# Five sum buffers and three result buffers in the node stage, and GpSimd in place of VectorE for mean and variance

## The chip, the cores and the metric

The kernel runs on one core of a Trainium2 chip. The metric is the device time of one execution in microseconds (us). Three runs of the kernel before gave 3214.12, 3215.41 and 3225.42 us; their median is 3215.41 us. VectorE is called DVE in the rows, ScalarE ACT, GpSimd POOL, TensorE PE, SyncE SP; ACTq and SPq are the queues on which ScalarE and SyncE issue transfers.

## What is computed

The kernel is one layer of a graph network with a residual and a layer norm. There are 50000 nodes with 160 features each and 25000 edges. Messages of the edges are summed into their nodes; then a small linear part and the residual are added, and each node's 160 values are normalised. Cut to what matters:

```
msgs = merge(m0 + d0, m1 + d1)                          # one row of 160 per edge
agg  = segment_sum(msgs, row, num_segments=N)
u0, u1   = tp(x0, x1, a0, a1, wu000, wu011, wu101, wu110)   # bilinear in x and agg
ud0, ud1 = lin(x0, x1, lu0, lu1)
y = x + (x + merge(u0 + ud0, u1 + ud1))
out = (y - mean(y)) / sqrt(var(y) + 1e-5)               # over each node's 160 values
```

## The kernel before

The kernel has two parts. The **edge part** walks over 49 tiles of 512 edges, computes what each edge brings to its node and scatters it by an indirect DMA into a table `acc` in device memory (50176 rows of 160). It takes the first 2939 of 3205.5 us, and the change touches nothing in it apart from one memset.

The **node stage** follows, since it reads `acc` only when the last scatter has landed. It walks over 49 tiles of 1024 nodes (`TN`; `NT` = 49); a tile is 128 partitions of `JN` = 8 nodes with 160 values, 640 KB. All engines are written out by hand in program order, each with its own loop over the tiles, and meet at semaphores. For tile n, in the order in which it passes through:

- **SyncE** loads the tile's rows of `acc` into the sum buffer `ya[n % NB]` (`acc_load`, L359, loop at L374 to L380). There are `NB` = 4 of them. The load of tile n waits for `n_norm`, that is until ScalarE has normalised tile n - 4 out of the same buffer. Behind each such load, on the same queue, SyncE issues the two loads of `x` for a later tile (`x_loads`, L352 and L353, 512 and 128 KB). There are 21 slots for `x` (`NXS`), 21 tiles are loaded ahead of the node stage, and so the first 28 turns of the loop that wait for a tile also issue loads of `x`; the last 17 `acc` loads go alone.
- **TensorE** multiplies the tile's `x` by the weights into one of two groups of PSUM banks (`node_lin`, L1056).
- **VectorE** adds PSUM to the `acc` rows in `ya` (L838, L840), takes the statistics of each of the 8 nodes (`bn_stats`, L844, x8), then the reciprocal of the standard deviation of the tile *before* (`node_inv`, L859), and then turns this tile's statistics into mean and variance (`bn_aggr`, L853, x8, into `mv`).
- **ScalarE** takes the square root (`node_sd`, L742) when `mv` is there. Its order is: root of tile n + 1, then normalisation of tile n.
- **GpSimd** (`node_scale`, L546) refines the reciprocal by one Newton step and forms a scale `rs` and a bias `nb` per node: seven operations on 128x8 values, most behind a semaphore wait on the one before.
- **ScalarE** normalises (`node_norm`, L750, x8) from `ya` into the result buffer `yo[n % NB]`, of which there are four as well, and issues the store to `out` on its own queue (L758). Before it writes into a result buffer it waits for the store of tile n - 4 out of it.

`bn_stats` leaves six numbers per node: count, mean and sum of squared deviations, once for the even and once for the odd half of the values. 

Of the kernel before, what the change touches and what calls it, by code (L numbers as in the profile page):

```python
# [5 lines left out]
N, E, F0, F1, C = 50000, 25000, 64, 32, 160  # L6
P = 128
# [6 lines left out]
JN = 8  # L14
JQ = 4
TN = P * JN
NT = -(-N // TN)
NB = 4
ROWS = NT * TN
ZSTEP = 7  # L20
EPS = 1e-5
# [96 lines left out]
def build(nc, x, xT, xQ, idx, srcT, attr, wm, w000, w110, wt, wl, c_sel, c_eyeb, c_eye, c_fold, c_place, c_sum,  # L118
          c_earlier, c_dump, out):
    f32, b16, i32 = mybir.dt.float32, mybir.dt.bfloat16, mybir.dt.int32  # L120
    ALU, ACT, AX = mybir.AluOpType, mybir.ActivationFunctionType, mybir.AxisListType
    ctx = ExitStack()
    with ctx:
        def sb(name, shape, dt=f32):
            return ctx.enter_context(nc.sbuf_tensor(name, shape, dt))

        def sem(name):
            return ctx.enter_context(nc.semaphore(name))
# [12 lines left out]
        zeros = sb("zeros", [P, 1, 2 * C])  # L141
# [28 lines left out]
        flat_arena = arena[:, :, :].rearrange("p n e -> p (n e)")  # L170
# [9 lines left out]
        dup = sb("dup", [P, J])  # L180
        first_of = sb("first_of", [P, J])
        one = sb("one", [P, 1])
        eps = sb("eps", [P, 1])
        sidx = sb("sidx", [P, J], i32)

        ya, yo = (flat_arena[:, o * NB * JN * C:(o + 1) * NB * JN * C].rearrange("p (b f) -> p b f", b=NB) for o in (0, 1))
        XW = TN + TN // JQ
        free = 2 * NB * JN * C
        small = flat_arena[:, free:free + 15 * NB * JN]
        free += 15 * NB * JN  # L190
        stats, mv, ve, sd, r0, hv, rs, nb, h2 = (
            small[:, o * NB * JN:(o + w) * NB * JN].rearrange("p (b j w) -> p b j w", b=NB, w=w)
            for o, w in ((0, 6), (6, 2), (8, 1), (9, 1), (10, 1), (11, 1), (12, 1), (13, 1), (14, 1)))
        ve, sd, r0, hv, rs, nb, h2 = (a[:, :, :, 0] for a in (ve, sd, r0, hv, rs, nb, h2))
        spare_rx = [RX[:, par, :, :].rearrange("p n e -> p (n e)") for par in range(2)]
        early = [front[:, n * XW:(n + 1) * XW] for n in range(5)]
        early += [spare_rx[1][:, n * XW:(n + 1) * XW] for n in range(2)]
# [16 lines left out]
        msg_weights_ready, weights_ready = sem("msg_weights_ready"), sem("weights_ready")  # L214
        wl_ready = sem("wl_ready")
        idx_cur, attr_cur = sem("idx_cur"), sem("attr_cur")
        parted, parted_v = sem("parted"), sem("parted_v")
        xj_in, xi_in = sem("xj_in"), sem("xi_in")
        hx_done, rx_done, mx_done, lx_done = sem("hx_done"), sem("rx_done"), sem("mx_done"), sem("lx_done")
        feat_pool, feat_copy = sem("feat_pool"), sem("feat_copy")  # L220
# [15 lines left out]
        nx_in = [sem(f"nx_in{b}") for b in range(NXS)]  # L236
        na_in = [sem(f"na_in{b}") for b in range(NB)]
        n_lin = sem("n_lin")
        n_sum = sem("n_sum")
        n_stats, n_aggr, n_mv, n_sd = sem("n_stats"), sem("n_aggr"), sem("n_mv"), sem("n_sd")  # L240
        n_inv, n_step, n_rs = sem("n_inv"), sem("n_step"), sem("n_rs")
        n_norm = sem("n_norm")
        n_out = [sem(f"n_out{b}") for b in range(NB)]

        NCONST = 8 * 16
        srcT_rows = srcT.rearrange("(t j) p -> t j p", j=J)
# [25 lines left out]
        def _(sp):  # L272
# [77 lines left out]
            def x_loads(n):  # L350
                slot = xslots[n % NXS]
                sp.dma_start(slot[:, 0:TN], xT[0:128, n * TN:(n + 1) * TN]).then_inc(nx_in[n % NXS], 16)  # L352
                sp.dma_start(slot[:, TN:XW], xQ[:, n * (TN // JQ):(n + 1) * (TN // JQ)]).then_inc(nx_in[n % NXS], 16)  # L353
# [20 lines left out]
            for n in range(NT):  # L374
# [3 lines left out]
                if n >= NB and NXS + n - NB < NT:  # L378
                    sp.wait_ge(n_lin, n - NB + 1)
                    x_loads(NXS + n - NB)  # L380
            for b in range(NB):
                sp.wait_ge(n_out[b], 16 * ((NT - b + NB - 1) // NB))

        @block.gpsimd
        def _(pool):
# [56 lines left out]
            def scatter(b, j, pos, first=False):  # L442
                pool.wait_ge(aux_evac, pos.after(f"ud{j // 2}"))
                pool.wait_ge(sidx_made, b + 1)
                pool.wait_ge(acc_zeroed, 16 * NT)
                if not (first and j == 0):
                    pool.wait_ge(scattered, b * 64 + 16 * j)
                pool.sem_inc(parted, 1)
                pool.indirect_dma_start(acc, bass.IndirectOffsetOnAxis(ap=sidx[:, j:j + 1], axis=0), UL[:, j, :], None,  # L449
                                        compute_op=ALU.add).then_inc(scattered, 16)  # L450
# [92 lines left out]
            for j in range(J):  # L543
                scatter(TILES - 1, j, tail)

            def node_scale(n):  # L546

                b = n % NB
                pool.wait_ge(n_aggr, n + 1)
                pool.tensor_scalar(ve[:, b, :], mv[:, b, :, 1], 1.0, EPS, ALU.mult, ALU.add).then_inc(n_mv, 1)  # L550
                pool.wait_ge(n_inv, n + 1)
                pool.tensor_tensor(hv[:, b, :], r0[:, b, :], r0[:, b, :], ALU.mult).then_inc(n_step, 1)
                pool.wait_ge(n_step, n * 4 + 1)
                pool.wait_ge(n_mv, n + 1)
                pool.tensor_tensor(h2[:, b, :], hv[:, b, :], ve[:, b, :], ALU.mult).then_inc(n_step, 1)
                pool.wait_ge(n_step, n * 4 + 2)
                pool.tensor_scalar(hv[:, b, :], h2[:, b, :], 0.5, -1.5, ALU.mult, ALU.add).then_inc(n_step, 1)
                pool.wait_ge(n_step, n * 4 + 3)
                pool.tensor_tensor(h2[:, b, :], r0[:, b, :], hv[:, b, :], ALU.mult).then_inc(n_step, 1)
                pool.wait_ge(n_step, n * 4 + 4)  # L560
                pool.tensor_tensor(nb[:, b, :], mv[:, b, :, 0], h2[:, b, :], ALU.mult)
                pool.tensor_scalar(rs[:, b, :], h2[:, b, :], -1.0, 0.0, ALU.mult, ALU.add).then_inc(n_rs, 1)  # L562

            for n in range(NT):
                node_scale(n)

        @block.scalar
        def _(act):
# [170 lines left out]
            def node_sd(n):  # L739
                b = n % NB  # L740
                act.wait_ge(n_aggr, n + 1)
                act.activation(sd[:, b, :], mv[:, b, :, 1], ACT.Sqrt, bias=eps[:, 0:1]).then_inc(n_sd, 1)  # L742

            def node_norm(n):
                b = n % NB
                act.wait_ge(n_rs, n + 1)
                if n >= NB:
                    act.wait_ge(n_out[b], n // NB * 16)
                for j in range(JN):
                    last = act.activation(yo[:, b, j * C:(j + 1) * C], ya[:, b, j * C:(j + 1) * C], ACT.Identity,  # L750
                                          bias=nb[:, b, j:j + 1], scale=rs[:, b, j:j + 1])
                last.then_inc(n_norm, 1)
                act.wait_ge(n_norm, n + 1)
                row = n * TN
                if n == NT - 1:
                    act.wait_ge(n_out[(n - 1) % NB], 16 * ((n - 1) // NB + 1))
                    row = N - TN
                act.dma_start(out[row:row + TN, :].rearrange("(p j) c -> p (j c)", p=P), yo[:, b, :]  # L758
                              ).then_inc(n_out[b], 16)

            node_sd(0)
            for n in range(NT):
                if n + 1 < NT:
                    node_sd(n + 1)
                node_norm(n)
# [3 lines left out]
        def _(dve):  # L769
# [44 lines left out]
            dve.memset(zeros[:, :, :], 0.0).then_inc(zeros_made, 1)  # L814
            dve.memset(XI[:, :, 0:FRONT_PAD], 0.0).then_inc(pads_made, 1)
            dve.memset(SX[:, :, :, :], 0.0).then_inc(pads_made, 1)
            dve.memset(eps[:, :], EPS)
            dve.memset(one[:, :], 1.0).then_inc(pads_made, 1)
            dve.wait_ge(tables_in, 32)
            dve.wait_ge(consts_in, NCONST)  # L820
# [11 lines left out]
            def node_stats(n):  # L832
                b = n % NB
                dve.wait_ge(n_lin, n + 1)
                dve.wait_ge(na_in[b], (n // NB + 1) * 16)
                y = ya[:, b, :].rearrange("p (j c) -> p j c", j=JN)
                lin = quads[n % 2]
                dve.tensor_tensor(y[:, :, 0:128], lin[:, 0:2, :].rearrange("p q (j c) -> p (q j) c", c=128),  # L838
                                  y[:, :, 0:128], ALU.add).then_inc(n_sum, 1)
                dve.tensor_tensor(y[:, :, 128:C], lin[:, 2, 0:JN * 32].rearrange("p (j c) -> p j c", c=32),  # L840
                                  y[:, :, 128:C], ALU.add).then_inc(n_sum, 1)
                dve.wait_ge(n_sum, n * 2 + 2)
                for j in range(JN):
                    last = dve.bn_stats(stats[:, b, j, :], ya[:, b, j * C:(j + 1) * C])  # L844
                last.then_inc(n_stats, 1)
                if n:
                    node_inv(n - 1)
                dve.wait_ge(n_stats, n + 1)
                if n >= NB:
                    dve.wait_ge(n_rs, n - NB + 1)  # L850
                dve.sem_inc(parted_v, 1)
                for j in range(JN):
                    last = dve.bn_aggr(mv[:, b, j, :], stats[:, b, j, :])  # L853
                last.then_inc(n_aggr, 1)

            def node_inv(n):
                b = n % NB
                dve.wait_ge(n_sd, n + 1)
                dve.reciprocal(r0[:, b, :], sd[:, b, :]).then_inc(n_inv, 1)  # L859

            for n in range(NT):
                node_stats(n)
# [280 lines left out]
```

## Time and profile of the kernel before

| what | us |
|---|---|
| median of three runs | 3215.41 |
| the profiled execution's own time | 3207.29 |
| its span | 3205.5 |
| edge part, until the first `acc` load of the node stage | 2939.57 |
| node stage, from there to the end | 265.9 |
| store of tile 0 issued | 2956.35 |
| store of tile 48 issued (the last) | 3202.11 |
| busy in the whole span: PE, DVE, ACT, POOL | 2836.3, 2831.7, 1118.9, 2484.7 |

The busy times of the whole span say little here, as nearly all of them lie in the edge part. What the change touches is read from the last 266 us alone: from the windows of that stretch, from the waits in it and from the timeline of single tiles. The store of a tile is issued within 0.03 us of the end of its normalisation, so the ACTq rows of L758 date each tile.

### The profile page before, as it was taken

The numbers are of one execution on the slowest core, as the hardware profiler recorded it, in microseconds if no ns is written. First come the engines' busy times: TensorE is split into PE (matmuls) and PEld (weight loads), VectorE is DVE, ScalarE is ACT, GpSimd is POOL, SyncE is SP. The second block draws the span as 40 slices with busy tenths as digits, with TensorE's granted clock in tenths as the row PEclk, the third lists the DMA queues.
The fourth block names the chain that finished last, engine by engine and source line by source line (L and its number), as shares of the span: only waits on it lengthen the run. The fifth ranks groups of instructions, "written<-read, shape, count | busy, mean of one in ns | idle before, by whom it ended". The sixth has DMA issues, their size and how long they took to land.

```text
span 3205.5 us, 56292 instructions
## 1 busy us (share of the span) xinstructions
PE 2836.3 (88%) x19845; PEld 1064.4 (33%) x19845; DVE 2831.7 (88%) x2310; ACT 1118.9 (35%) x2757; POOL 2484.7 (78%) x1866
## 2 busy tenths in 40 slices
PE   4859999999999999999999999999999999995664
PEld 1213333333333333333333333333333333333554
DVE  3849999999998999999899999999989999994777
ACT  2313333333333333333333333323333333322667
POOL 5648888888888888888888888888888888873222
PEclk9979999999999999999999999999999999997887
DMA  9978889889898898888888889888888888986997
GB/s 299 326 204 190 194 179 200 194 182 200 185 195 186 190 201 189 195 190 192 191 183 194 190 193 199 189 186 195 188 196 183 192 192 181 202 188 242 382 337 252
DMA packets 191153, 668.76 MB, mean 209 GB/s; under 512 B 32896, under 2 KB 96384, under 8 KB 140800
## 3 DMA queue, kind: packets, MB, share of 16 engines
q1 hardware_dynamic: 136720, 586.66, 76.2%
q0 software_dynamic: 47040, 48.21, 8.5%
q10 hardware_dynamic: 7344, 33.30, 2.6%
q8 instruction: 23, 0.38, 0.0%
q14 instruction: 26, 0.21, 0.0%
HBM read 523.53 MB, written 86.70 MB: 190 GB/s over the span
## 4 chain that ended last, share of the span: by engine, by line
issue 27%; POOL 25%; PE 24%; DMA 17%; DVE 4%; ACT 2%; SPq 1%; POOLq 1%; ACTq 0%; DVEq 0%
DMA acc<-UL,sidx 8%; DMA front<-x_dram,icur 7%; POOL arena L468 7%; PE banks L901 6%; PE banks L923 5%; PE banks L886 4%; POOL front L406 4%; POOL front L404 4%; DVE arena L799 3%; POOL acc L449 2%; PE banks L982 2%; PE banks L985 2%; POOL arena L458 2%; ACT ST L613 1%; PE banks L879 1%
## 5 line engine op out<-in xcount | busy, mean ns | idle before, releaser
L799 DVE TENSOR_TENSOR arena<-banks,RX 128x3072 f32<-128x3072 f32 x392 | 1312.6, 3348 | 14.5 <-DMA RX<-RX 14.5
L790 DVE TENSOR_TENSOR arena<-banks,RX 128x1024 f32<-128x1024 f32 x588 | 716.8, 1219 | 253.0 <-PE banks L879 193.3
L923 PE MATMUL banks<-arena,sum 128*32 128x512 f32 x4704 | 759.9, 604 | 32.4 <-POOL arena L470 32.0
L901 PE MATMUL banks<-arena,weights 128*32 128x512 f32 x6272 | 759.8, 602 | 0.0
L776 DVE TENSOR_TENSOR arena<-banks,arena 128x2048 f32<-128x2048 f32 (+1 forms) x392 | 685.8, 1749 | 10.3 <-DMA arena<-xs 5.8
L929 PE MATMUL banks<-arena,weights 128*32 128x512 f32 x1176 | 554.8, 594 | 0.0
L458 POOL TENSOR_TENSOR arena<-RX,arena 128x1024 f32<-128x1024 f32 x196 | 491.3, 2517 | 19.6 <-DMA arena<-xs 18.9
L468 POOL TENSOR_TENSOR arena<-arena 128x1024 f32<-128x1024 f32 x196 | 467.9, 2387 | 24.3 <-DVE arena L790 22.5
L470 POOL TENSOR_TENSOR arena<-arena 128x1024 f32<-128x1024 f32 x196 | 464.7, 2371 | 15.4
L449 POOL DMA_INDIRECT acc<-UL,sidx x196 | 316.7, 1616 | 195.4 <-DMA acc<-UL,sidx 128.4
L886 PE MATMUL banks<-RX,weights 64*128 64x512 f32 x784 | 444.7, 648 | 22.2 <-DVE arena L799 21.7
L887 PE MATMUL banks<-XT,weights 64*128 64x512 f32 x784 | 444.8, 648 | 0.0
L923 PEld LDWEIGHTS banks<-arena,sum 128*32 128x32 f32 x4704 | 189.6, 111 | 511.1 <-issue 509.9
L613 ACT ACTIVATE front<-banks 128x512 f32<-128x512 f32 (+1 forms) x245 | 145.8, 596 | 566.0 <-PE banks L967 564.2
L901 PEld LDWEIGHTS banks<-arena,weights 128*32 128x32 f32 x6272 | 164.5, 109 | 345.2 <-issue 338.0
L404 POOL DMA_INDIRECT front<-x_dram,icur x196 | 194.4, 992 | 93.5 <-issue 49.3
L879 PE MATMUL banks<-ST,sel 32*128 32x512 bf16 x1176 | 230.1, 388 | 21.2 <-DVE arena L790 19.7
L619 ACT ACTIVATE RX<-banks 32x512 f32<-32x512 f32 x294 | 173.0, 589 | 204.5 <-PE banks L971 110.1
L406 POOL DMA_INDIRECT front<-x_dram,icur x196 | 188.6, 962 | 59.8 <-issue 59.8
L613 ACT ACTIVATE UL<-banks 128x320 f32<-128x320 f32 x196 | 85.8, 438 | 372.0 <-DMA acc<-UL,sidx 137.4
L967 PE MATMUL banks<-eye,front 128*128 128x128 f32 (+1 forms) x980 | 161.6, 289 | 26.1 <-ACT RX L619 24.1
L750 ACT ACTIVATE arena<-arena 128x160 f32<-128x160 f32 x392 | 166.6, 507 | 22.1 <-POOL arena L562 21.3
(92 smaller groups left out, 3041.8 us busy)
## 6 DMA issues: line engine op xcount, KB each, us to landing
arena<-xs SPq DMA_DIRECT2D x784, 512.0 KB, 6.4
RX<-RX SPq DMA_DIRECT2D x288, 192.0 KB, 8.1
acc<-zeros SPq DMA_DIRECT2D x49, 640.0 KB, 11.3
arena<-acc SPq DMA_DIRECT2D x49, 640.0 KB, 6.6
out_dram<-arena ACTq DMA_DIRECT2D x49, 640.0 KB, 6.6
rows<-srcT_dram SPq DMA_DIRECT2D x49, 256.0 KB, 7.2
arena<-xT_dram SPq DMA_DIRECT2D x18, 512.0 KB, 6.7
front<-xT_dram SPq DMA_DIRECT2D x15, 512.0 KB, 7.8
```

Of the source, the lines that this page charges most:

```text
L449: pool.indirect_dma_start(acc, bass.IndirectOffsetOnAxis(ap=sidx[:, j:j + 1], axis=0), UL[:, j, :], None, compute_op=ALU.add).then_inc(sca ...
L458: pool.tensor_tensor(half, RX[:, par, 0:1, :].to_broadcast((128, 2, T)), half, ALU.mult).then_inc(ps_made, 1)
L468: pool.tensor_tensor(q, part[:, :, 0, :], part[:, :, 1, :], ALU.add).then_inc(q_half, 1)
L470: pool.tensor_tensor(q, q, part[:, :, 2, :], ALU.add).then_inc(q_made, 1)
L776: dve.tensor_tensor(PA[:, b, 0:n, :], a0_bank[:, :, 0:T].to_broadcast((128, n, T)), PA[:, b, 0:n, :], ALU.mult).then_inc(pa_made, 1)
L790: dve.tensor_tensor(out, p_banks[:, :, 0:T], by, ALU.mult).then_inc(p_made, 1)
L799: dve.tensor_tensor(ZZ[:, h, :, :].rearrange("p (n k) e -> p n k e", n=2), z_banks[:, :, 0:T].rearrange("p n (k e) -> p n k e", k=1) .to_b ...
L886: pe.matmul(z_banks[:, 0, 0:T], WT[0:64, s, :], RX[0:64, par, 0, :], start=True, stop=True)
L887: pe.matmul(z_banks[:, 1, 0:T], WT[64:128, s, :], XT[64:128, par, :], start=True, stop=True).then_inc(z_filled, 1)
L901: last = pe.matmul(acc0[32 * q:32 * q + 32, 0:T], W000[:, 4 * s + i, o:o + 32], PA[:, s % 4, i, :], start=(s == 0 and half == 0), stop=False)
L923: last = pe.matmul(acc1[32 * k:32 * k + 32, 0:T], sum4[:, 28 - 4 * s:60 - 4 * s], ZZ[:, s % 2, 3 * n + k, :], start=(s == 0 and n == 0), s ...
L929: last = pe.matmul((acc1, acc0)[n][96:128, 0:T], W110[:, c, 32 * n:32 * n + 32], QB[:, (c // 2) % 2, c % 2, :], start=(c == 0 and n == 0), ...
```

## The change

- Five sum buffers `ya` in place of four (`NB`), and three result buffers `yo` in place of four (`NY`); together eight as before. The load of tile n into `ya` now waits for the normalisation of tile n - 5, and the loads of `x` shift by one turn of the loop with it, so that the same `x` load stands behind the end of the same normalisation as before. Normalisation n waits for the store of tile n - 3.
- VectorE's eight `bn_aggr` of each tile are gone, with two waits before them. GpSimd does their work in a new function `node_aggr`: eight operations on 128x8 values that join the even and odd halves of the `bn_stats` numbers into `mean` and `ve` (variance plus epsilon). They take the place of one operation of `node_scale` that formed `ve`. GpSimd's order is now: `node_aggr` of tile n + 1, then `node_scale` of tile n.
- ScalarE takes the root of `ve` with a bias of zero, where it took that of the variance with a bias of epsilon.

```diff
-NB = 4
+NB = 5
+NY = 3
...
-            for b in range(NB):
-                sp.wait_ge(n_out[b], 16 * ((NT - b + NB - 1) // NB))
+            for b in range(NY):
+                sp.wait_ge(n_out[b], 16 * ((NT - b + NY - 1) // NY))
...
+            def node_aggr(n):
+
+                b = n % NB
+                even, odd = stats[:, b, :, 0:3], stats[:, b, :, 3:6]
+                pool.wait_ge(n_stats, n + 1)
+                pool.tensor_tensor(apart_by[:, b, :], even[:, :, 1], odd[:, :, 1], ALU.subtract).then_inc(n_part, 1)
+                pool.tensor_tensor(within[:, b, :], even[:, :, 2], odd[:, :, 2], ALU.add).then_inc(n_part, 1)
+                pool.tensor_tensor(twice[:, b, :], even[:, :, 1], odd[:, :, 1], ALU.add).then_inc(n_part, 1)
+                pool.wait_ge(n_part, n * 6 + 1)
+                pool.tensor_tensor(between[:, b, :], apart_by[:, b, :], apart_by[:, b, :], ALU.mult).then_inc(n_part, 1)
+                pool.wait_ge(n_part, n * 6 + 3)
+                pool.tensor_scalar(mean[:, b, :], twice[:, b, :], 0.5, 0.0, ALU.mult, ALU.add)
+                pool.tensor_scalar(within[:, b, :], within[:, b, :], 1.0 / C, EPS, ALU.mult, ALU.add).then_inc(n_part, 1)
+                pool.wait_ge(n_part, n * 6 + 4)
+                pool.tensor_scalar(between[:, b, :], between[:, b, :], 0.25, 0.0, ALU.mult, ALU.add).then_inc(n_part, 1)
+                pool.wait_ge(n_part, n * 6 + 6)
+                pool.tensor_tensor(ve[:, b, :], within[:, b, :], between[:, b, :], ALU.add).then_inc(n_aggr, 1)
+
             def node_scale(n):
...
                 pool.wait_ge(n_aggr, n + 1)
-                pool.tensor_scalar(ve[:, b, :], mv[:, b, :, 1], 1.0, EPS, ALU.mult, ALU.add).then_inc(n_mv, 1)
                 pool.wait_ge(n_inv, n + 1)
...
-                pool.tensor_tensor(nb[:, b, :], mv[:, b, :, 0], h2[:, b, :], ALU.mult)
+                pool.tensor_tensor(nb[:, b, :], mean[:, b, :], h2[:, b, :], ALU.mult)
...
+            node_aggr(0)
             for n in range(NT):
+                if n + 1 < NT:
+                    node_aggr(n + 1)
                 node_scale(n)
...
-                act.activation(sd[:, b, :], mv[:, b, :, 1], ACT.Sqrt, bias=eps[:, 0:1]).then_inc(n_sd, 1)
+                act.activation(sd[:, b, :], ve[:, b, :], ACT.Sqrt, bias=zeros[:, 0, 0:1]).then_inc(n_sd, 1)
...
-                b = n % NB
+                b, o = n % NB, n % NY
                 act.wait_ge(n_rs, n + 1)
-                if n >= NB:
-                    act.wait_ge(n_out[b], n // NB * 16)
+                if n >= NY:
+                    act.wait_ge(n_out[o], n // NY * 16)
...
                 if n:
                     node_inv(n - 1)
-                dve.wait_ge(n_stats, n + 1)
-                if n >= NB:
-                    dve.wait_ge(n_rs, n - NB + 1)
-                dve.sem_inc(parted_v, 1)
-                for j in range(JN):
-                    last = dve.bn_aggr(mv[:, b, j, :], stats[:, b, j, :])
-                last.then_inc(n_aggr, 1)
```

GpSimd in the node stage, one tile of it, before (a row is a line of the code, the operation, what it writes and reads, and the semaphores that it waits for):

```order
L550 TENSOR_SCALAR arena<-arena 128x8 [waits n_aggr]
L552 TENSOR_TENSOR arena<-arena 128x8 [waits n_inv]
L555 TENSOR_TENSOR arena<-arena 128x8 [waits n_mv,n_step]
L557 TENSOR_SCALAR arena<-arena 128x8 [waits n_step]
L559 TENSOR_TENSOR arena<-arena 128x8 [waits n_step]
L561 TENSOR_TENSOR arena<-arena 128x8 [waits n_step]
L562 TENSOR_SCALAR arena<-arena 128x8
```

GpSimd at the same place after, first the part of tile n + 1, up to the first operation for tile n (L569):

```order
L551 TENSOR_TENSOR arena<-arena 128x8 [waits n_stats]
L552 TENSOR_TENSOR arena<-arena 128x8
L553 TENSOR_TENSOR arena<-arena 128x8
L555 TENSOR_TENSOR arena<-arena 128x8 [waits n_part]
L557 TENSOR_SCALAR arena<-arena 128x8 [waits n_part]
L558 TENSOR_SCALAR arena<-arena 128x8
L560 TENSOR_SCALAR arena<-arena 128x8 [waits n_part]
L562 TENSOR_TENSOR arena<-arena 128x8 [waits n_part]
L569 TENSOR_TENSOR arena<-arena 128x8 [waits n_inv,n_aggr]
```

Behind L569 the five other operations of `node_scale` follow as before: 14 operations per tile in place of seven, and the eight of the next tile stand ahead of the six of this one.

VectorE in the node stage, one tile before, in which L859 belongs to the tile ahead:

```order
L838 TENSOR_TENSOR arena<-banks,arena 128x8x128
L840 TENSOR_TENSOR arena<-banks,arena 128x8x32
L844 BN_STATS arena<-arena 128x6 x8
L859 RECIPROCAL arena<-arena 128x8
L853 BN_AGGR arena<-arena 128x2 x8
```

and after, where the next tile's sum (L856 is L838 of before) follows on the reciprocal:

```order
L856 TENSOR_TENSOR arena<-banks,arena 128x8x128
L858 TENSOR_TENSOR arena<-banks,arena 128x8x32
L862 BN_STATS arena<-arena 128x6 x8
L870 RECIPROCAL arena<-arena 128x8
L856 TENSOR_TENSOR arena<-banks,arena 128x8x128
```

Nothing stands in the place of L853.

## Rows read from the trace of the kernel before

**Rows 1.** Windows: us, busy per engine (instructions), PE clock, DMA share, GB/s.

```profile
2939.57:2957.00 17.43, 8.93 (x60) 8.36 (x60) 13.11 (x57) 4.21 (x11) 2.66 (x14) 0.75 0.39 150
2957.00:3100.00 143.00, 84.95 (x528) 79.46 (x529) 111.96 (x504) 99.70 (x243) 35.58 (x184) 0.83 0.99 371
2980.00:2990.00 10.00, 6.29 (x40) 5.81 (x40) 8.15 (x38) 8.10 (x21) 2.71 (x14) 0.83 1.02 397
3110.00:3190.00 80.00, 50.04 (x311) 46.65 (x310) 68.19 (x314) 59.65 (x146) 22.45 (x116) 0.82 0.80 272
```

**Rows 2.** Waits between 2956 and 3105 us: us in total, times, longest.

```profile
ACT arena L742 <- DVE arena L853: 31.2, 26, 3.4
DVE arena L838 <- DMA arena<-acc: 27.9, 25, 3.0
```

**Rows 3.** Waits between 3105 and 3206 us.

```profile
ACT arena L742 <- DVE arena L853: 14.0, 17, 2.1
DVE arena L838 <- DMA arena<-acc: 10.4, 12, 2.0
```

**Rows 4.** DMA issues, 2957 to 3100 us: count, KB, median us to landing.

```profile
arena<-acc SPq DMA_DIRECT2D x27, 640.0 KB, 7.6
out_dram<-arena ACTq DMA_DIRECT2D x27, 640.0 KB, 7.5
```

**Rows 5.** DMA issues, 3110 to 3190 us.

```profile
out_dram<-arena ACTq DMA_DIRECT2D x17, 640.0 KB, 5.9
arena<-acc SPq DMA_DIRECT2D x16, 640.0 KB, 5.7
```

**Rows 6.** Timeline of one tile's way, second stretch: start us, us, engine, line.

```profile
3156.01 1.23 DVE L838 TENSOR_TENSOR arena<-banks,arena 128x1024 f32<-128x1024 f32 x1 [0.97 <-DMA arena<-acc]
...
3157.60 1.91 DVE L844 BATCH_NORM_STATS2 arena<-arena 128x6 f32<-128x160 f32 x8
...
3159.43 0.18 DVE L859 RECIPROCAL arena<-arena 128x8 f32<-128x8 f32 x1
3159.70 0.64 DVE L853 BATCH_NORM_AGGREGATE arena<-arena 128x2 f32<-128x6 f32 x8
3159.70 0.20 POOL L552 TENSOR_TENSOR arena<-arena 128x8 f32<-128x8 f32 x1 [3.53 <-DVE arena L859]
...
3160.99 0.20 POOL L562 TENSOR_SCALAR arena<-arena 128x8 f32<-128x8 f32 x1
3161.23 3.40 ACT L750 ACTIVATE arena<-arena 128x160 f32<-128x160 f32 x8 [0.55 <-POOL arena L562]
3161.27 0.20 POOL L550 TENSOR_SCALAR arena<-arena 128x8 f32<-128x8 f32 x1
...
3164.65 0.36 ACTq L758 DMA_DIRECT2D out_dram<-arena  x1
```

**Rows 7.** Groups of GpSimd's operations in the node stage: busy us, mean ns.

```profile
L561 POOL TENSOR_TENSOR arena<-arena 128x8 f32<-128x8 f32 x49 | 9.9, 202 | 3.8
L562 POOL TENSOR_SCALAR arena<-arena 128x8 f32<-128x8 f32 x49 | 9.6, 196 | 0.0
```

**Rows 8.** Timeline of ScalarE, the first two tiles of the node stage.

```profile
2952.93 3.40 ACT L750 ACTIVATE arena<-arena 128x160 f32<-128x160 f32 x8 [0.59 <-POOL arena L562]
2956.35 0.39 ACTq L758 DMA_DIRECT2D out_dram<-arena  x1
...
2957.10 3.40 ACT L750 ACTIVATE arena<-arena 128x160 f32<-128x160 f32 x8
```

**Rows 9.** Timeline of ScalarE's queue: the stores of tiles 31, 47 and 48.

```profile
3121.51 0.36 ACTq L758 DMA_DIRECT2D out_dram<-arena  x1
...
3198.24 0.34 ACTq L758 DMA_DIRECT2D out_dram<-arena  x1
3202.11 0.34 ACTq L758 DMA_DIRECT2D out_dram<-arena  x1
```

**Rows 10.** All 49 stores of L758, from issue to landing.

```profile
DMA to landing us min/median/max: 2.9/6.6/9.1
```

More of the change, by code:

```diff
@@ L182, in build @@
         one = sb("one", [P, 1])
-        eps = sb("eps", [P, 1])
         sidx = sb("sidx", [P, J], i32)
-        ya, yo = (flat_arena[:, o * NB * JN * C:(o + 1) * NB * JN * C].rearrange("p (b f) -> p b f", b=NB) for o in (0, 1))
+        ya = flat_arena[:, 0:NB * JN * C].rearrange("p (b f) -> p b f", b=NB)
         XW = TN + TN // JQ
[L188 to L194, printed above, removed]
+        free = (NB + NY) * JN * C
+        yo = flat_arena[:, NB * JN * C:free].rearrange("p (b f) -> p b f", b=NY)
+        small = flat_arena[:, free:free + 18 * NB * JN]
+        free += 18 * NB * JN
+        stats = small[:, 0:6 * NB * JN].rearrange("p (b j w) -> p b j w", b=NB, w=6)
+        mean, twice, apart_by, within, between, ve, sd, r0, hv, rs, nb, h2 = (
+            small[:, o * NB * JN:(o + 1) * NB * JN].rearrange("p (b j) -> p b j", b=NB) for o in range(6, 18))
         spare_rx = [RX[:, par, :, :].rearrange("p n e -> p (n e)") for par in range(2)]
@@ L216, in build @@
         idx_cur, attr_cur = sem("idx_cur"), sem("attr_cur")
-        parted, parted_v = sem("parted"), sem("parted_v")
+        parted = sem("parted")
         xj_in, xi_in = sem("xj_in"), sem("xi_in")
@@ L239, in build @@
         n_sum = sem("n_sum")
-        n_stats, n_aggr, n_mv, n_sd = sem("n_stats"), sem("n_aggr"), sem("n_mv"), sem("n_sd")
+        n_stats, n_aggr, n_part, n_sd = sem("n_stats"), sem("n_aggr"), sem("n_part"), sem("n_sd")
         n_inv, n_step, n_rs = sem("n_inv"), sem("n_step"), sem("n_rs")
         n_norm = sem("n_norm")
-        n_out = [sem(f"n_out{b}") for b in range(NB)]
+        n_out = [sem(f"n_out{b}") for b in range(NY)]
         NCONST = 8 * 16
@@ L553, in node_scale @@
                 pool.wait_ge(n_step, n * 4 + 1)
-                pool.wait_ge(n_mv, n + 1)
                 pool.tensor_tensor(h2[:, b, :], hv[:, b, :], ve[:, b, :], ALU.mult).then_inc(n_step, 1)
@@ L741, in node_sd @@
                 act.wait_ge(n_aggr, n + 1)
-                act.activation(sd[:, b, :], mv[:, b, :, 1], ACT.Sqrt, bias=eps[:, 0:1]).then_inc(n_sd, 1)
+                act.activation(sd[:, b, :], ve[:, b, :], ACT.Sqrt, bias=zeros[:, 0, 0:1]).then_inc(n_sd, 1)
             def node_norm(n):
-                b = n % NB
+                b, o = n % NB, n % NY
                 act.wait_ge(n_rs, n + 1)
-                if n >= NB:
-                    act.wait_ge(n_out[b], n // NB * 16)
+                if n >= NY:
+                    act.wait_ge(n_out[o], n // NY * 16)
                 for j in range(JN):
-                    last = act.activation(yo[:, b, j * C:(j + 1) * C], ya[:, b, j * C:(j + 1) * C], ACT.Identity,
+                    last = act.activation(yo[:, o, j * C:(j + 1) * C], ya[:, b, j * C:(j + 1) * C], ACT.Identity,
                                           bias=nb[:, b, j:j + 1], scale=rs[:, b, j:j + 1])
@@ L755, in node_norm @@
                 if n == NT - 1:
-                    act.wait_ge(n_out[(n - 1) % NB], 16 * ((n - 1) // NB + 1))
+                    act.wait_ge(n_out[(n - 1) % NY], 16 * ((n - 1) // NY + 1))
                     row = N - TN
-                act.dma_start(out[row:row + TN, :].rearrange("(p j) c -> p (j c)", p=P), yo[:, b, :]
-                              ).then_inc(n_out[b], 16)
+                act.dma_start(out[row:row + TN, :].rearrange("(p j) c -> p (j c)", p=P), yo[:, o, :]
+                              ).then_inc(n_out[o], 16)
             node_sd(0)
@@ L816, in _ @@
             dve.memset(SX[:, :, :, :], 0.0).then_inc(pads_made, 1)
-            dve.memset(eps[:, :], EPS)
             dve.memset(one[:, :], 1.0).then_inc(pads_made, 1)
```

## The prediction

> **What bounds the kernel now.** The page's slices come first: only the last three and a third belong to the node stage, so the whole change plays in 266 of 3205.5 us, and a tenth of the stage is worth 0.8% of the kernel. The windows then split that stage in three [rows 1]. In the first 17 us the first four tiles run and the DMA engines are busy for 0.39 of the time. From 2957 to 3100 us, while loads of x go out beside the loads of acc and the stores, the DMA engines are busy 0.99 of the time at 371 GB/s: this **first stretch** is bound by bytes. From 3110 to 3190 us, with the loads of x over, the share is 0.80 at 272 GB/s and no engine is full (DVE 68 of 80 us, ACT 60): this **second stretch** waits on latency. The waits name the same thing in both: DVE's sum waits for the load of acc, and ACT waits for DVE behind it [rows 2, 3]. The load itself waits for a free sum buffer, so the question is how long one buffer goes round.
>
> That round is read from one tile [rows 6] and the landing times [rows 5]. From the end of a tile's bn_stats to the normalisation of the tile ahead of it: 3159.51 to 3161.23, 1.72 us. Normalisation and issue of the next load: 3161.23 to 3164.65, 3.42 us. Landing of that load: 5.7 us. Sum and statistics: 3156.01 to 3159.51, 3.50 us. Together 14.34 us. Since the normalisation follows the statistics of the tile *behind* it, the round with four buffers takes three tile periods: 14.34 / 3 = 4.78 us. The stores of tiles 31 and 48 lie 80.60 us apart over 17 periods, 4.74 each [rows 9]. The round explains the second stretch.
>
> **The change part by part.** *bn_aggr off VectorE.* The eight take 0.64 us per tile, and the next sum could start where L853 starts, 3.69 us after the last [rows 6]. DVE's floor per tile falls to 3.7 us. As DVE waits in both stretches, this alone gives nothing.
>
> *node_aggr on GpSimd, ahead of node_scale.* An operation costs 0.20 us [rows 7]; what counts is from one start to the next: about 0.28 where a wait stands between (3160.99 to 3161.27) and, as an estimate, 0.17 where none does, because L552 to L562, five steps with four waits, take 1.29 [rows 6]. The eight have three steps without a wait and four with one: 0.51 + 1.12 + 0.20 = 1.83 us to the end of the last, and 1.91 to the first of node_scale. GpSimd starts 0.1 us behind the statistics; before, node_scale began 0.19 behind them. So normalisation comes about 1.8 us later after the statistics: 1.72 becomes 3.52. GpSimd's own load is 1.91 + 1.57 = 3.5 us per tile, below the period. Here the move costs, not gains. The reciprocal's wait on the root is covered: its root was taken a tile earlier.
>
> *Five sum buffers.* The round becomes 3.52 + 3.42 + 5.7 + 3.50 = 16.14 us over four periods: 4.04 us. That is below what ScalarE needs: with everything ready, normalisation follows on normalisation in 4.17 us (2952.93 to 2957.10 [rows 8]; root, eight activations, wait, store issue). So ScalarE becomes the bound of the second stretch, at 4.17. The slack in the round is 0.5 us over four tiles, and landings scatter by about that, so I take 4.25 and keep 4.17 and 4.5 as ends.
>
> *Three result buffers.* Normalisation waits for the third store back. At 4.17 us per tile that one was issued 3 x 4.17 - 3.42 = 9.1 us earlier; stores land in 5.9 us there [rows 5], at most in 9.1 [rows 10]. In the first stretch, at 5.2 us per tile, 12.2 us stand against 7.5 [rows 4]. I cost it at nothing; if landings rose above 9.1 it would show at once.
>
> *First stretch.* The DMA engines stay the bound, so I count bytes. What paces tile 31 is the load of acc for tile 32, the last one that stands behind loads of x. Between the store of tile 0 and its landing, 85 transfers of 0.655 MB (640 KB) move now: 29 loads of acc, 28 of x, 28 stores. With a buffer more it stands ahead of one load of x and one store fewer, and one load of acc more has gone out in the idle 17 us at the start: 82 transfers. Three transfers, 1.97 MB, at 371 GB/s are 5.3 us. Idle DMA time, 0.01 of 143 us, may go too: 1.4 us at most. Against it: the first normalisation starts later by 1.8 less the 0.64 of the first bn_aggr, 1.2 us, and the longer way from statistics to normalisation costs 1.8 at the end. Tile 31's store leaves 5.3 + 0.7 - 1.2 - 1.8 = 3.0 us earlier (2.3 to 3.7).
>
> *Second stretch.* From the store of tile 31 to that of tile 48, 80.6 us now. After: 16 periods of 4.25 and a last one of 3.87 without a root (3198.24 to 3202.11 [rows 9]), 71.9 us: 8.7 us less. By 4.17 it is 10.0, by 4.5 it is 4.7. The store of tile 48 then lands as now.
>
> **Sum:** 3.0 + 8.7 = 11.7 us (7 to 13.7). From the profiled execution's 3207.3 us this gives 3195.6; that execution lies 8.1 us under the median of the runs, 3215.4, and against this median the forecast is 3204 us, 0.36% faster. A measurement can tell about 0.5%, 16 us, from no change.
>
> **The rivals.** *More buffers bring more bytes per second.* If the first stretch is held by loads that come too late, a deeper queue raises its rate. For it: ten microseconds in it ran at 397 GB/s [rows 1]. Against it: the share is 0.99 already. At 397 the 82 transfers (53.7 MB) take 135.3 us in place of 144.8 at 371: 9.5 us more, 21 in all, 3194 us. The Trainium skill bears on this ("DMA: Bandwidth & Descriptors", Specifications): it puts the limit from HBM per core at about 358 GB/s and the fabric's ceiling at 435. By the first there would be nothing to gain in this stretch; the trace's 371 GB/s over 143 us does not agree with it, being above, so that limit does not lower this rival's chance.
>
> *DMA keeps the second stretch too.* If a higher pace lengthens the landings, the round gives nothing back. It would need a landing of 4 x 4.78 - 10.44 = 8.7 us in place of 5.7. For it: a share of 0.80. Against it: load and store are issued within the same moment already, and 272 GB/s lie far under 371. Then only the first stretch's 3 us are left: 3212 us. The same time comes out if the hand-overs on GpSimd eat the buffer, at 3.0 us per tile over what I have.
>
> *GpSimd becomes the bound: slower.* Ten of its 14 operations start behind a wait, and now they run beside bn_stats, next to which the trace shows none of them. If GpSimd had to wait out an instruction of bn_stats each time (1.91 / 8 = 0.24 us [rows 6]), a step of 0.25 would become 0.49, a tile 14 x 0.49 = 6.9 us, and the 48 periods from the first store to the last 331 in place of 245.8 us: 3300 us. It decides from 4.78 us per tile in the second stretch, a step of 0.34. Against it: beside VectorE's sums and bn_aggr the operations of 128x8 hold 196 to 202 ns on average over all 49 tiles [rows 7], and node_aggr starts when the statistics are done, so that it overlaps them only late. The Trainium skill ("SBUF — State Buffer", SBUF: two separate sides) says that GpSimd shares a port pair with those VectorE operations that run in a two-port mode or have two SBUF inputs, and that the loser waits out the whole instruction; the sums here read PSUM and SBUF, and no run here shows a lock. By that rule the price would be the one above, if bn_stats were such an operation.
>
> **How the numbers follow.** Forecast, 7 to 14 us faster: 0.62. Higher byte rate, 14 to 25 faster: 0.16. DMA keeps both, 0 to 7 faster: 0.16. GpSimd bound: 0.06. The range from 3193 to 3212 takes in the first two and part of the third, and leaves out the slower end. Faster by over 0.5%: most of the second and a share of the first by the scatter of runs (the three shown spread over 11 us): 0.25. Slower by over 0.5%: 0.05. Within: 0.70.
>
> **What would show it.** In the profile of the changed kernel: ScalarE's normalisations 4.2 to 4.3 us apart between 3110 and 3185 us and DVE's wait for acc there nearly gone (10.4 us now [rows 3]); L856 following 3.7 us on L856 at the start; GpSimd from statistics to scale in 3.4 us; the first normalisation near 2954.1; the store of tile 31 near 3118.5 and that of tile 48 near 3190; acc landing near 10 us in the first stretch, as the load queues earlier for the same bytes, with a rate near 371 GB/s. Wrong would be: periods near 4.8 with ScalarE waiting for GpSimd (L769 behind L578) or for stores of out; GpSimd's steps over 0.34 us; a first stretch well over 380 GB/s.

## The result and the profile after

The changed kernel took 3186.58 us in the median of six runs, 33.7 us less than the 3220.3 us of the kernel before in the same comparison: a ratio of 0.9894 with a 95% interval of 0.9867 to 0.9921. The forecast was 3204 us, 0.36% faster; the gain is about three times that. A later comparison, in which the kernel before took 3201.9 us, gave 0.9931 (0.9898 to 0.9964).

The profiled execution took 3200.61 us with a span of 3198.8 us, only 6.7 us less than before. Its edge part was 18.7 us longer, which is read from the first `acc` load of the node stage. First the row of before, then that of after (the first start stands behind the three durations):

```profile
L359 SPq DMA_DIRECT2D arena<-acc x49: 319/326/731, 2939.6 to 3183.6; - x49
```

```profile
L359 SPq DMA_DIRECT2D arena<-acc x49: 319/326/722, 2958.2 to 3174.8; - x49
```

With two decimals the starts are 2939.57 and 2958.24. So the node stage, counted from this load to the end of the span, fell from 265.9 to 240.6 us: **25.3 us**. All that follows is read in it, for nothing in the edge part was changed. Its stores of tiles 0, 31 and 48, on ScalarE's queue, answer to [rows 8, 9]:

```profile
2975.78 0.39 ACTq L777 DMA_DIRECT2D out_dram<-arena  x1
...
3123.74 0.36 ACTq L777 DMA_DIRECT2D out_dram<-arena  x1
...
3195.45 0.34 ACTq L777 DMA_DIRECT2D out_dram<-arena  x1
```

| part of the node stage, us | before | after | gain | forecast |
|---|---|---|---|---|
| first load to store of tile 0 | 16.8 | 17.5 | -0.8 | -1.2 |
| store of tile 0 to 31 (first stretch) | 165.2 | 148.0 | **17.2** | 4.2 |
| store of tile 31 to 48 (second stretch) | 80.6 | 71.7 | 8.9 | 8.7 |

The windows of the two stretches, with the columns of [rows 1] (the last two are DMA share and GB/s):

```profile
2977.00:3118.00 141.00, 94.01 (x579) 87.64 (x580) 103.31 (x319) 109.21 (x267) 74.57 (x406) 0.81 1.02 406
3130.00:3180.00 50.00, 31.86 (x220) 29.95 (x220) 41.40 (x128) 42.91 (x108) 29.68 (x162) 0.90 0.92 314
```

The first stretch carries the same bytes per tile at 406 GB/s in place of 371, with the DMA share at 1.02 in place of 0.99 (a share a little above 1 is as the profile gives it). The landing times there, which answer to [rows 4]:

```profile
arena<-acc SPq DMA_DIRECT2D x30, 640.0 KB, 9.0
out_dram<-arena ACTq DMA_DIRECT2D x30, 640.0 KB, 7.5
```

Loads of `acc` land later than before (9.0 against 7.6 us), stores just as soon (7.5). Waits in that stretch, 2976 to 3124 us, and below them two of those between 3124 and 3200 us, against [rows 2, 3]:

```profile
DVE arena L856 <- DMA arena<-acc: 36.4, 29, 3.2
ACT arena L769 <- POOL arena L578: 17.8, 25, 1.1
...
ACT arena L769 <- DMA out_dram<-arena: 1.0, 1, 1.0
```

```profile
DVE arena L856 <- DMA arena<-acc: 8.3, 9, 2.0
ACT arena L761 <- ACT arena L769: 6.3, 14, 0.7
```

VectorE still waits for `acc` while `x` is loaded. It does so in the second stretch too, 8.3 us in 9 waits; the prediction had this wait nearly gone (10.4 us in 12 before, in a longer window). For a store ScalarE waited once in 49 tiles, for 1.0 us. One tile's way in the second stretch answers to [rows 6]:

```profile
3136.97 1.91 DVE L862 BATCH_NORM_STATS2 arena<-arena 128x6 f32<-128x160 f32 x8
...
3138.96 0.21 POOL L551 TENSOR_TENSOR arena<-arena 128x8 f32<-128x8 f32 x1 [2.49 <-DVE arena L862]
...
3139.29 0.21 POOL L553 TENSOR_TENSOR arena<-arena 128x8 f32<-128x8 f32 x1
3139.46 0.20 POOL L555 TENSOR_TENSOR arena<-arena 128x8 f32<-128x8 f32 x1
3139.62 0.20 POOL L557 TENSOR_SCALAR arena<-arena 128x8 f32<-128x8 f32 x1
...
3140.44 0.20 POOL L562 TENSOR_TENSOR arena<-arena 128x8 f32<-128x8 f32 x1
...
3140.60 0.20 POOL L569 TENSOR_TENSOR arena<-arena 128x8 f32<-128x8 f32 x1
3140.76 1.91 DVE L862 BATCH_NORM_STATS2 arena<-arena 128x6 f32<-128x160 f32 x8
...
3141.89 0.20 POOL L578 TENSOR_SCALAR arena<-arena 128x8 f32<-128x8 f32 x1
3142.12 3.40 ACT L769 ACTIVATE arena<-arena 128x160 f32<-128x160 f32 x8 [1.01 <-POOL arena L578]
```

From the end of the statistics (3138.88) to the normalisation it is 3.24 us, where 1.72 stood before and 3.52 were forecast: the steps to L555, L557 and L569 take 0.16 to 0.17 us, not 0.28, as what each waits for has ended before. Where ScalarE has its inputs ready, tile follows on tile in 4.02 us. The forecast had 4.17, from a tile whose normalisation (2957.10 in [rows 8]) began just behind the end of GpSimd's L562, at 2957.06, so it seems to have held a wait for GpSimd that is covered here:

```profile
3132.96 3.38 ACT L769 ACTIVATE arena<-arena 128x160 f32<-128x160 f32 x8
...
3136.98 3.39 ACT L769 ACTIVATE arena<-arena 128x160 f32<-128x160 f32 x8
```

### The profile page after: what moved, and what is told of

It is laid out like the page before. It is cut to its first block, busy times and chain, and to the rows that moved or that the text cites. A ratio compares the mean times of both kernels' runs of the same rounds, so it can differ in the third digit from the quotient of the medians.

```text
span 3198.8 us, 56193 instructions
## 1 busy us (share of the span) xinstructions
PE 2838.2 (89%) x19845; PEld 1062.0 (33%) x19845; DVE 2800.3 (88%) x1917; ACT 1117.6 (35%) x2757; POOL 2543.9 (80%) x2209
## 4 chain that ended last, share of the span: by engine, by line
POOL 23%; PE 22%; DMA 21%; issue 21%; DVE 4%; ACT 4%; SPq 3%; POOLq 1%; another core or an unknown queue 0%; ACTq 0%; DVEq 0%
DMA front<-x_dram,icur 10%; DMA acc<-UL,sidx 7%; POOL arena L468 7%; PE banks L912 5%; PE banks L934 5%; PE banks L897 4%; POOL front L406 4%; POOL front L404 4%; DMA arena<-acc 3%; POOL acc L449 2%; PE banks L993 2%; PE banks L996 2%; DVE arena L818 2%; SPq L306 2%; ACT arena L769 2%
```

## The experiments

**One part at a time.** What needs a cause is the first stretch: it was costed as bound by bytes, and gained 17 us. The first run makes the buffer change alone, on the kernel before:

```diff
-NB = 4
+NB = 5
+NY = 3
...
-                    act.wait_ge(n_out[b], n // NB * 16)
+                    act.wait_ge(n_out[o], n // NY * 16)
```

> Five sum buffers and three result buffers alone; VectorE keeps bn_aggr, GpSimd its seven operations. Theory A (the round of a sum buffer set the byte rate of the first stretch, and a DMA share of 0.99 hid room): the first stretch runs at 405 to 415 GB/s as in the changed kernel, about 4.8 us per tile, 147 us from the store of tile 0 to that of tile 31; in the second stretch VectorE's floor with bn_aggr (4.40 us from sum to sum) is the bound, 17 periods in about 74 us; node stage about 242 us, 24 us shorter than before. Theory B (taking bn_aggr off VectorE, or the new work on GpSimd, raised the rate): the first stretch stays near 371 GB/s and 165 us, only the second gains 6 us.

Measured: 0.9911 of the kernel before (0.9888 to 0.9933), node stage 238.8 us, 27.1 less than before and no longer than the changed kernel's 240.6, which has GpSimd's part added. First stretch 147.2 us, second 71.5. Its first-stretch window and the landing of `acc`:

```profile
2958.00:3104.00 146.00, 94.77 (x620) 88.30 (x620) 128.40 (x588) 113.85 (x277) 41.65 (x213) 0.86 1.01 403
```

```profile
arena<-acc SPq DMA_DIRECT2D x27, 640.0 KB, 10.5
```

Theory B falls and theory A holds so far: the fifth buffer raises the rate, and it does so without GpSimd. One number of the expectation was off: VectorE's floor with `bn_aggr` is not 4.40 but 4.21 us, sum to sum, when it waits for nothing:

```profile
3133.45 1.19 DVE L840 TENSOR_TENSOR arena<-banks,arena 128x1024 f32<-128x1024 f32 x1
...
3137.66 1.19 DVE L840 TENSOR_TENSOR arena<-banks,arena 128x1024 f32<-128x1024 f32 x1
```

The second run is the other half, the changed kernel with four and four buffers:

```diff
-NB = 5
-NY = 3
+NB = 4
+NY = 4
```

> The aggregation on GpSimd alone, four sum and four result buffers as before. Theory A: the round grows from 14.34 to 16.14 us over three periods: second stretch 5.38 us per tile (91 us for 17 periods, 11 more than before), first stretch 5.6 to 5.7 us per tile at about 345 GB/s (175 us, 10 more); in all about 20 us slower than before, 0.6%. Theory B: first stretch faster than 165 us, rate well over 371 GB/s.

Measured: 1.0054 of the kernel before (1.0028 to 1.008), node stage 282.5 us, 16.6 longer; first stretch 173.3 us, second 88.4. GpSimd's part alone makes the kernel slower in both stretches, and the rate of the first falls:

```profile
2961.00:3133.00 172.00, 108.86 (x601) 102.22 (x600) 107.97 (x332) 113.53 (x278) 78.94 (x428) 0.74 0.94 344
```

```profile
arena<-acc SPq DMA_DIRECT2D x28, 640.0 KB, 6.2
```

**Was it the buffer, or the time that it takes to go round?** With four buffers as before, the round is made shorter instead: ScalarE normalises four of the eight nodes of each partition and leaves the others out; every transfer stays.

```diff
-                for j in range(JN):
+                for j in range(JN // 2):
                     last = act.activation(yo[:, b, j * C:(j + 1) * C], ya[:, b, j * C:(j + 1) * C], ACT.Identity,
```

> The kernel before with its four sum buffers, with the normalisation of four of the eight nodes per partition left out, so that ScalarE's part of the round is 1.7 us shorter and all transfers stay. Theory A: the first stretch rises to about 400 GB/s (4.9 us per tile or less) with four buffers; second stretch at VectorE's floor of 4.40 us. Theory C (four buffers give the DMA engines no more than 371 GB/s, whatever the round): first stretch stays at 5.3 us per tile.

Measured, in one run with its profile: first stretch 154.9 us, 10.3 less than before, at 389 GB/s; second 76.1.

```profile
2973.00:3108.00 135.00, 82.91 (x529) 77.51 (x530) 112.30 (x505) 55.47 (x135) 36.20 (x187) 0.83 1.00 389
```

```profile
arena<-acc SPq DMA_DIRECT2D x27, 640.0 KB, 7.8
```

Theory C falls: with the same four buffers and the same bytes the rate goes up by 18 GB/s when ScalarE's work is halved. It falls short of the 400 expected; why is not shown.

**Is there a ceiling?** Six sum buffers, three result buffers, `bn_aggr` on VectorE:

```diff
-NB = 5
+NB = 6
 NY = 3
```

> Six sum buffers and three result buffers, bn_aggr on VectorE (20 slots for x in place of 21). Theory A with a ceiling: the first stretch already runs at the DMA engines' ceiling with five, so the sixth buffer only lengthens the landing of acc (10.5 to about 14 us) and the rate stays at 405 to 415 GB/s; node stage 236 to 240 us, no difference to five that can be measured. If the rate still follows the number of buffers: 430 GB/s, 8 us less.

Measured: 0.9899 (0.9859 to 0.9939), node stage 237.9 us, first stretch 144.1.

```profile
2954.00:3094.00 140.00, 90.53 (x600) 84.58 (x600) 125.23 (x571) 110.83 (x272) 41.05 (x210) 0.88 1.02 409
```

```profile
arena<-acc SPq DMA_DIRECT2D x28, 640.0 KB, 15.0
```

The landing grows by 4.5 us and the rate hardly at all: by this run, bytes do bind from here on, at about 409 GB/s. The stores, on their own queue, landed in 7.4 us with five buffers and with six, while the loads went from 10.5 to 15.0. The Trainium skill ("DMA: Bandwidth & Descriptors", Queues, rings and completion order) has each DMA engine take turns between the queues that have work; the trace agrees, as a longer load queue delayed no store. This fits that three result buffers were enough.

**The result buffers.** Five sum and four result buffers, `bn_aggr` on VectorE:

```diff
 NB = 5
-NY = 3
+NY = 4
```

> Five sum buffers and four result buffers, bn_aggr on VectorE (20 slots for x). The third result buffer less costs nothing by the prediction: ScalarE does not wait for stores, node stage 239 us as with three. If three result buffers held something back: 3 us or more shorter.

Measured in one run: node stage 239.7 us against 238.8 with three. The buffer given up cost nothing.

**The changed kernel again.**

> The changed kernel once more. In the traces its node stage is 25.3 us shorter than before (240.6 against 265.9), while the medians of the runs differed by 34 us. If the edge part, in which nothing changed, only varies from run to run (the node stage began at 2939.6, 2958.2, 2939.9, 2942.7, 2956.4 and 2955.9 us in the six traces so far), the ratio comes out near 0.992. If the change also shortens the edge part: 0.9895 again. The node stage takes 239 to 242 us either way.

Measured: 0.9931, 22 us less than before, node stage 239.4 us, within 1.2 us of the first trace. Where the stage begins scatters more: between 2918.5 and 2958.2 us in the twelve traces of this study, of which the ten of the runs here come from three chips. Over the nine comparisons the gain of the medians lies between 4 us below and 8 us above that of the node stage in the traces. The 8 us are those of the first comparison, so they are within the scatter; that they are nothing else was not shown.

**Spreading the bytes.** If the first stretch is bound by bytes and the second is not, the loads of `x` should reach further into the second. The runs below issue five of them in seven turns of SyncE's loop:

```diff
-                if n >= NB and NXS + n - NB < NT:
-                    sp.wait_ge(n_lin, n - NB + 1)
-                    x_loads(NXS + n - NB)
+                while NXS + late_x < NT and n >= NB + late_x * 7 // 5:
+                    sp.wait_ge(n_lin, late_x + 1)
+                    x_loads(NXS + late_x)
+                    late_x += 1
```

On the changed kernel:

> The changed kernel with its 28 late loads of x spread over 38 turns of the loop in place of 28 (one at turn 5, then five in seven turns). Theory A with a ceiling near 412 GB/s for bytes: 1.78 MB per tile in place of 1.97, 4.35 us per tile while x is loaded and 4.05 after: about 205 us from the store of tile 0 to that of tile 48 in place of 219.7, some 14 us faster than the changed kernel, 0.985 of the kernel before. If the pace of the first stretch is held by something else (GpSimd's chain, landing times): no change against the changed kernel.

Measured: 0.9933 (0.9909 to 0.9957), node stage 245.2 us, 4.6 *longer* than without. The first 31 tiles gained 3.1 us (144.9 in place of 148.0), but the other 17, into which the loads of `x` now reach, lost 7.6 (79.4 in place of 71.7). The rate of the first stretch fell back from the ceiling:

```profile
2980.00:3100.00 120.00, 78.33 (x490) 73.54 (x491) 88.13 (x276) 92.42 (x229) 62.81 (x343) 0.81 0.99 383
```

The stores come in bunches, about four at ScalarE's pace of 4.0 us and then three at 5.3 to 6.1. One such slow group:

```profile
2990.16 0.36 ACTq L779 DMA_DIRECT2D out_dram<-arena  x1
2995.78 0.36 ACTq L779 DMA_DIRECT2D out_dram<-arena  x1
3001.86 0.36 ACTq L779 DMA_DIRECT2D out_dram<-arena  x1
3007.15 0.36 ACTq L779 DMA_DIRECT2D out_dram<-arena  x1
3011.18 0.36 ACTq L779 DMA_DIRECT2D out_dram<-arena  x1
```

On five buffers with `bn_aggr` on VectorE, whose round is 1.5 us shorter:

> Five sum and three result buffers, bn_aggr on VectorE, and the 28 late loads of x spread over 38 turns of the loop. Theory A: spreading failed in the run before because the round with GpSimd's chain (10.44 us and the landing) left no slack and the loads bunched; with VectorE's aggregation the round is 8.64 us and the landing, so landings up to 4 x 4.18 - 8.64 = 8.1 us are covered and the pace is VectorE's 4.18 us: 48 periods in 203 to 208 us in place of 218.7, 11 to 15 us faster than five buffers alone, 0.987 of the kernel before. Theory D (the loads that come in uneven turns bunch the transfers whatever the round): pace stays at 4.6 to 4.7 us, no faster than five buffers alone.

Measured: 0.9896 (0.9863 to 0.993), node stage 232.7 us, 6.1 less than without the spreading, half of what was expected; the store of tile 0 to that of 48 took 212.6 us. Between these two kernels the shorter round makes the difference between loss and gain; bunches remain, smaller. Six buffers are to cover them:

> Six sum and three result buffers, bn_aggr on VectorE, the late loads of x spread as in the run before. Theory A: the round covers landings up to 5 x 4.18 - 8.64 = 12.3 us, so VectorE's pace of 4.2 us holds nearly throughout: 203 us from the store of tile 0 to that of tile 48 in place of 212.6 with five, node stage 224 us, 42 us shorter than before, ratio 0.987. If bunching, and not the round, sets what is left: 232 us as with five.

Measured: 0.9861 (0.9837 to 0.9885), 3149.2 us against 3193.65 on the same chip, node stage 227.3 us: 38.6 us shorter than before and better than both kernels. The store of tile 0 to that of tile 48 took 207.1 us, 203 expected. VectorE's pace of 4.2 us now holds for most tiles, and its window shows it busy for 137.65 of 144 us with the DMA engines at their ceiling beside it:

```profile
2936.00:3080.00 144.00, 86.83 (x670) 80.44 (x671) 137.65 (x635) 124.00 (x303) 45.44 (x233) 0.98 1.02 408
```

With VectorE nearly full at last, the move to GpSimd is tried once more:

> The same with the aggregation on GpSimd. Theory A: the round of 10.44 us covers landings up to 5 x 4.03 - 10.44 = 9.7 us, ScalarE's pace is 4.03 in place of VectorE's 4.18; where that holds, 196 us from the store of tile 0 to that of tile 48, about 7 us less than with VectorE, and the move to GpSimd pays for the first time. If landings of 8 to 10 us eat it: 203 us or more, no better than with VectorE.

Measured: 0.986 (0.9831 to 0.9888), node stage 226.6 us. VectorE is relieved (117.53 of 144 us), but the DMA engines are at their ceiling, 410 GB/s, and VectorE now waits 21.8 us for `acc` in this window, where it waited 1.9 us in the run before. So the bytes hold the pace that ScalarE could take: 205.7 us from the first store to the last, where 196 were expected if ScalarE's pace held. The gain is 0.7 us, which nothing here can tell from none:

```profile
2941.00:3085.00 144.00, 97.44 (x662) 91.85 (x661) 117.53 (x365) 122.83 (x306) 86.27 (x468) 0.86 1.02 410
```

## Why the prediction was wrong

**The step that failed** is the first stretch, "The DMA engines stay the bound, so I count bytes", at a fixed 371 GB/s. It rested on a share of 0.99, read as a rate that could not rise. In its place the runs show a stretch that was paced by the round of its four buffers: with a fifth it ran at 403 to 406 GB/s, and with four and a shorter round at 389. The share does not tell these apart: 0.99 went with 371 GB/s and, with the loads of `x` spread, with 383, 1.00 with 389, 1.01 and 1.02 with 403 to 410. The rate in short slices does. Here it is in 40 equal slices, first of the kernel before (2957 to 3100 us), then of the changed kernel (2976 to 3118 us):

```profile
GB/s 286 322 382 409 419 368 326 388 408 392 312 408 395 385 359 398 356 364 413 385 331 395 359 407 389 293 379 411 387 233 389 388 335 369 377 367 403 343 380 410
```

```profile
GB/s 224 368 353 408 414 420 417 415 397 413 415 414 413 416 413 415 412 420 404 404 412 418 419 408 414 415 409 414 411 418 412 409 416 406 410 413 402 416 415 337
```

Before, slices of over 400 GB/s alternate with others down to 233; after, the rate stays between 397 and 420 from the fourth slice to the last but one. So 371 was the mean of a rate that rose and fell, and no ceiling. Why the engines count as busy in most of the slow slices, the traces do not show; it stays open.

The prediction worked out a round of the sum buffer, divided by the periods that it may take, but for the second stretch alone. Put to the first stretch, with the landing of each run's own row and the pace as the mean period from the store of tile 7 to that of tile 27 (all in us but the periods):

| kernel | round without landing | landing | periods | round per tile | measured |
|---|---|---|---|---|---|
| before | 8.64 | 7.6 | 3 | 5.41 | 5.33 |
| GpSimd alone, four buffers | 10.16 | 6.2 | 3 | 5.45 | 5.49 |
| half the normalisation, four buffers | 6.9 | 7.8 | 3 | 4.90 | 4.99 |
| five buffers alone | 8.64 | 10.5 | 4 | 4.79 | 4.82 |
| changed kernel | 10.16 | 9.0 | 4 | 4.79 | 4.78 |
| six buffers | 8.64 | 15.0 | 5 | 4.73 | 4.72 |

Here 8.64 is 1.72 + 3.42 + 3.50 of the prediction, 6.9 has half of the normalisation's 3.40, and 10.16 has GpSimd's measured 3.24 in place of 1.72. That every row agrees does not yet say what sets the pace, since landing and round go together: the kernel with six buffers agrees too, and there the bytes bind. What a change does tells more. With four buffers, a round made 1.7 us shorter or 1.5 longer moved the pace, to 4.99 and 5.49 us, though with the longer one the landing gave way by 1.4 us. From five buffers to six, the landing took nearly all of it and the pace stayed within 0.1 us. So the kernel before was held by its round in *both* stretches. Four buffers ask for too little at a time; with five the rate is flat, and the landing stretches until the pace is that of the bytes, 1.97 MB per tile at about 410 GB/s, 4.8 us. Where bytes bind, GpSimd's longer chain is paid out of the landing (9.0 in place of 10.5 us), which fits that it neither helps nor hurts with five buffers.

The rival "more buffers bring more bytes per second" had the mechanism, at a chance of 0.16. Its price, 21 us in all, was short as well: it took 397 GB/s, ten microseconds of before, for the rate, and 406 is what came over the whole stretch; the slices of before, above, had reached 419. Of the two figures that are named there from the Trainium skill ("DMA: Bandwidth & Descriptors", Specifications), the trace does not agree with the 358 GB/s as a limit: the first stretch ran at 406 GB/s over 141 us, above it and 7% under the 435 for the fabric.

**Right** were the second stretch (71.7 us measured, 71.9 forecast); the later start (0.8 us for 1.2); the result buffers at no cost; and "here the move costs, not gains" for GpSimd, which the run with four buffers shows at 16.6 us. That the second stretch came out to 0.2 us is in part luck. The forecast was 4.25 us per tile for ScalarE's own pace of 4.17 and some scatter. That pace is 4.02, and 12 of the 16 periods keep to it within 0.15 us, but four take 4.6 to 5.2 us, and the mean is 4.24. And the reason was right in part only: five buffers with VectorE's `bn_aggr` take 71.5 us too, at VectorE's 4.2 us per tile, so ScalarE's lower floor bought nothing. The rival in which the DMA engines keep this stretch needed landings of 8.7 us; they took 6.4. The rival in which GpSimd waits for VectorE is out: beside `bn_stats`, where no row showed them before, its operations take as long as elsewhere (L578, 0.20 us, within the statistics that start at 3140.76 in the timeline above; each of the 14 takes 196 to 208 ns on average over all 49 tiles), and its chain was shorter than forecast.

## What to carry to other kernels

A DMA share near one does not show that a stretch is bound by its bytes. Look at the rate in short slices first: where it swings, as in the kernel before, the engines could carry more; a flat one, as in the changed kernel, is what a ceiling looked like here. Then work out the round of the buffer that paces the stretch: landing plus everything until it is free, over the buffers less those in use. If that gives the measured period, the loads wait for buffers, and a run with one more buffer tells the rest: here the fifth raised the mean rate to that of the good slices of before, and the sixth only lengthened the landing. And work that is moved off an engine which waits is only a longer path; here it gained no more than the runs can tell from nothing even where that engine was nearly full.

## What was not expected of the hardware

The DMA engines carried 403 to 410 GB/s, loads and stores mixed, over 140 us and more, where the kernel before had shown such rates only in short slices. A longer queue of loads (landing 7.6 to 15.0 us) left the landing of stores on the other queue at 7.4 to 7.7 us. And loads issued five in seven turns, in place of each turn, did not even out the traffic in the changed kernel but bunched it, and cost 4.6 us there.
